# Gates of the experts spread to all partitions by transfers through outside memory, in a kernel of attention and expert layers

## The chip, the cores and the metric

One core of one Trainium2 chip runs the whole program. Its engines work side by side and wait for each other by semaphores: TensorE multiplies matrices (PE in the profile; its loads of the stationary operand are PEld), VectorE (DVE), ScalarE (ACT) and GpSimd (POOL) work on elements, SyncE (SP) issues transfers. ScalarE and GpSimd issue some transfers too. The metric is the device time in microseconds of one execution.

## The reference

The input is x, 8 elements of 256 tokens with 128 channels, and a context of 256 tokens with 64 channels for each. Two layers run over it. Both have attention, over the element itself and over its context, with 16 heads (8 channels per head in the first layer, 32 in the second), and then a layer of experts. The part that the change touches is the expert layer. Cut to it, with `m` = 0 for the first layer and 1 for the second:

```python
logits = xn @ router_W + router_b          # xn: x normalised; 15 experts (m=0), 64 experts (m=1)
w      = softmax(logits), kept for the 3 (m=0) or 8 (m=1) largest, 0 elsewhere
h_e    = relu(xn @ W1[e] + b1[e])          # m=0, 128 hidden units for each expert; silu for m=1, 32 units
out    = sum over e of w[:, e] * (h_e @ W2[e] + b2[e])
out   += shared(xn)                        # m=0: one expert of 128 units; m=1: two of 256
x      = x + out
```

## The kernel before, in words

An element's 256 tokens are two tiles of 128. Activations are kept transposed, channels on partitions and tokens along the free side, in 31 buffers called pages. The eight banks of PSUM take the results of TensorE.

All experts are computed for all tokens, and the gate, which is 0 for most, is multiplied in. Work goes in steps of 128 hidden units. For the first layer one step is one expert: 15 routed steps and a shared one. For the second layer four experts of 32 units stand under each other in one step: 16 routed steps and 4 shared. So an element has 31 routed and 5 shared steps, and eight elements have 248 routed and 40 shared ones.

The names of the steps of an expert stage, as they stand in `chain` and as functions further down, are these. `ro` is the router's product on TensorE, `r1`, `r2`, `r3` on VectorE and `rx` on ScalarE make the gates, with tokens on partitions. `ct` turns them, so that experts are on partitions. `cshi` (ScalarE) copies them to the tile `CS` rounded to float32r, and `cslo` (VectorE) puts what rounding left into rows further down of `CS`. `mf` adds the experts' second bias into the bank of the sum, four products. `pair` (GpSimd) issues the transfer of two steps' weights from outside memory. `eu` (TensorE) is the up-projection of one step (line 1279, one float32 product which the trace counts as two), and behind it in the same bank the spreading product (line 1285): a matrix of zeros and ones, `pick`, times `CS`, which puts the gate of the step's expert on each of its 128 hidden units. `ea` (ScalarE) applies the function, `eg` (VectorE) multiplies by the gates, and `ed` (TensorE, line 1292) is the down-projection that adds to the bank of the sum.

Nothing runs in program order of elements. A planner (`Plan`) takes all steps of all eight elements with their durations, the steps they wait for and the buffers they take and give, and at each point lets the engine that can start first take the ready step with the lowest rank. The rank is a step's earliest time in its own element, plus the element's offset (`OFFSETS`), plus a bias by name (`BIAS`); a change of ScalarE's function table costs a penalty. A step with `late` is a transfer that lands so much later than its issue ends. What comes out is a fixed order for each engine; at run time the engines only follow it and wait.

## Time and profile before

| what | us |
|---|---|
| median of 3 runs | 1127.83 |
| lowest and highest run | 1127.49, 1128.85 |
| the profiled execution | 1131.19 |
| its span, first to last instruction | 1129.5 |
| TensorE busy | 1012.7 |
| VectorE busy | 718.9 |
| ScalarE busy | 667.6 |
| GpSimd busy | 340.3 |

The profile comes from one execution with its own time, 1131.19 us. Busy time of TensorE is the union of its products, which overlap each other. Line numbers are those of the kernel before. In the chain of waits each stretch of time is put down to the instruction, the transfer or the sequencer (SPq, ACTq) that everything else waited for.

### The profile page before, as it was taken

How to read it: one execution, taken by the hardware profiler on the slowest of the kernel's cores; microseconds unless marked ns; L12 is line 12 of the kernel's file. 1: busy time of each engine (PE TensorE's matmuls, PEld its weight loads, DVE VectorE, ACT ScalarE, POOL GpSimd, SP SyncE). 2: the span in 40 equal slices, each digit the busy share in tenths (PEclk: the TensorE clock that was granted, in tenths of full speed). 3: DMA queues.
4: the chain of work that ended last, by engine and by line, in shares of the span. 5: the costliest groups of instructions: out<-in, count | busy, mean ns of one | idle time of the engine just before them, and what ended most of it. 6: DMA issues, size and time to landing. Idle time of an engine off the chain costs nothing.

```text
span 1129.5 us, 24370 instructions
## 1 busy us (share of the span) xinstructions
PE 1012.7 (90%) x9564; PEld 791.3 (70%) x9564; DVE 718.9 (64%) x1968; ACT 667.6 (59%) x1448; POOL 340.3 (30%) x566
## 2 busy tenths in 40 slices
PE   5668969998989899999999869889999999999988
PEld 4346657577668667779876747756887778877877
DVE  6665765867837885766754945495656656565442
ACT  4445545575575556764776378347666658566543
POOL 6122322323422512442422116133242343202221
PEclk9686969999999899999999989999999999999998
DMA  6423173164164525264246503624362360742332
GB/s 245 140 94 122 43 180 106 42 183 107 46 171 133 125 55 122 59 155 122 62 111 178 172 12 88 198 67 105 85 166 63 91 159 26 186 91 77 99 96 63
DMA packets 46739, 125.53 MB, mean 111 GB/s; under 512 B 12704, under 2 KB 17824, under 8 KB 46368
## 3 DMA queue, kind: packets, MB, share of 16 engines
q1 hardware_dynamic: 34336, 85.69, 28.8%
q0 software_dynamic: 11520, 37.76, 11.7%
q8 instruction: 76, 1.25, 0.5%
q10 hardware_dynamic: 768, 0.53, 0.2%
q14 instruction: 39, 0.32, 0.1%
HBM read 59.44 MB, written 13.11 MB: 64 GB/s over the span
## 4 chain that ended last, share of the span: by engine, by line
PE 49%; DVE 20%; DMA 11%; ACT 9%; SPq 6%; issue 2%; ACTq 1%; POOL 1%; POOLq 0%; DVEq 0%
PE bank L1292 9%; PE bank L1279 9%; DVE t_negmax L1668 8%; ACT t_probs L1473 5%; DMA t_pair<-in_pieces 5%; SPq L807 4%; PE bank L1164 3%; PE bank L1343 3%; DVE t_negmax L1667 3%; PE bank L1127 3%; PE bank L1215 2%; PE bank L1190 2%; PE bank L1285 2%; DMA t_slot1q<-t_page 2%; PE bank L1386 2%
## 5 line engine op out<-in xcount | busy, mean ns | idle before, releaser
L1473 ACT ACTIVATE t_probs<-bank 128x512 f32<-128x512 f32 (+1 forms) x512 | 254.7, 591 | 64.5 <-PE bank L1152 40.0
L1668 DVE TENSOR_REDUCE t_negmax<-bank 128x2 f32<-128x512 f32 x384 | 245.3, 684 | 38.9 <-PE bank L1127 27.1
L1523 ACT ACTIVATE t_page<-bank,t_resident 128x256 f32<-128x256 f32 x288 | 131.9, 477 | 144.7 <-PE bank L1285 125.3
L1771 DVE TENSOR_TENSOR t_page<-bank,t_page 128x256 f32<-128x256 f32 x248 | 101.2, 422 | 141.3 <-ACT t_page L1523 136.0
L1279 PE MATMUL bank<-t_page,t_pair 128*128 128x256 f32 x576 | 176.4, 400 | 15.6 <-DMA t_pair<-in_pieces 14.2
L1292 PE MATMUL bank<-t_pair,t_page 128*128 128x128 f32 x1152 | 158.3, 278 | 3.5 <-DVE t_page L1771 3.1
L1292 PEld LDWEIGHTS bank<-t_pair,t_page 128*128 128x128 f32 x1152 | 143.9, 192 | 14.5 <-DVE t_page L1771 5.9
L994 POOL DMA_DIRECT2D t_pair<-in_pieces x144 | 79.7, 556 | 180.1 <-PE bank L1292 179.7
L884 POOL TENSOR_TENSOR t_rstd<-t_ve,t_minus_half 128x2 f32<-128x2 f32 x80 | 56.6, 710 | 231.7 <-DVE t_ve L1599 160.4
L1285 PE MATMUL bank<-t_CS,t_pick 128*128 128x256 f32 x248 | 120.4, 485 | 0.0
L1279 PEld LDWEIGHTS bank<-t_page,t_pair 128*128 128x128 f32 x576 | 92.5, 199 | 27.6 <-DMA t_pair<-in_pieces 18.0
L1127 PE MATMUL bank<-t_slot1k,t_slot1q 96*128 96x256 f32 x512 | 93.9, 308 | 5.8 <-DMA t_slot1k<-t_stage_hi 3.3
L1164 PE MATMUL bank<-t_slot1q,t_slot1k 128*128 128x256 f32 x512 | 90.0, 306 | 5.4 <-DMA t_slot1q<-t_page 3.4
L1127 PEld LDWEIGHTS bank<-t_slot1k,t_slot1q 96*128 96x128 f32 x512 | 71.3, 192 | 18.8 <-DMA t_slot1k<-t_stage_hi 5.8
L1164 PEld LDWEIGHTS bank<-t_slot1q,t_slot1k 128*128 128x128 f32 x512 | 70.3, 194 | 17.7 <-issue 5.2
L1480 ACT ACTIVATE t_page<-bank 128x256 f32<-128x256 f32 x128 | 50.4, 407 | 54.4 <-PE bank L1190 36.8
L1667 DVE TENSOR_REDUCE t_negmax<-bank 128x3 f32<-128x384 f32 x128 | 64.5, 551 | 20.9 <-PE bank L1112 20.5
L1343 PE MATMUL bank<-t_probs,t_sum_lhs 128*32 128x256 f32 x1024 | 67.1, 383 | 1.1 <-ACT t_probs L1473 1.0
L1215 PE MATMUL bank<-t_probs,t_V 128*32 128x256 f32 (+3 forms) x1024 | 65.4, 385 | 2.0 <-ACT t_probs L1473 0.9
L963 POOL TENSOR_SCALAR_AFFINE_SELECT t_probs<-t_probs 128x512 f32<-128x512 f32 x64 | 39.1, 633 | 87.4 <-ACT t_probs L1473 87.4
L1190 PE MATMUL bank<-t_probs,t_V 128*32 128x128 f32 (+1 forms) x1280 | 58.9, 317 | 0.4 <-DVE t_page L1680 0.2
L1444 ACT ACTIVATE t_stage_hi<-bank 128x512 fp32r<-128x512 f32 x64 | 37.6, 596 | 35.0 <-PE bank L1301 27.1
(160 smaller groups left out, 1693.1 us busy)
## 6 DMA issues: line engine op xcount, KB each, us to landing
t_pair<-in_pieces POOLq DMA_DIRECT2D x144, 256.0 KB, 3.6
t_slot1q<-t_stage_hi SPq DMA_DIRECT2D x128, 128.0 KB, 2.6
t_slot1k<-t_stage_hi SPq DMA_DIRECT2D x128, 128.0 KB, 2.5
t_slot1q<-t_stage_lo SPq DMA_DIRECT2D x64, 128.0 KB, 2.7
t_slot1k<-t_stage_lo SPq DMA_DIRECT2D x64, 128.0 KB, 2.5
hold<-t_stage_hi SPq DMA_DIRECT2D x28, 256.0 KB
t_slot0q<-hold SPq DMA_DIRECT2D x12, 512.0 KB, 4.3
t_slot0k<-hold SPq DMA_DIRECT2D x12, 512.0 KB, 5.1
```

Of the source, the lines that this page charges most:

```text
L1127: ins = pe.matmul(dst[:, t * S:(t + 1) * S], q[:, t * P:(t + 1) * P], k[:, :], start=True, stop=True)
L1164: ins = pe.matmul(dst[:, t * S:(t + 1) * S], k[:, t * P:(t + 1) * P], q[:, :], start=True, stop=True)
L1215: ins = pe.matmul(dst[32 * j:32 * j + wide, q0:S], v[:, at:at + wide], e[:, j, t * S:t * S + S - q0], start=t == 0, stop=t == T - 1, tile_ ...
L1279: ins = pe.matmul(dst[:, 0:S], expert(b, m, e)[:, 0:C], page(b, "xT", (1, 6)[m])[:, :], start=True, stop=True)
L1285: ins = pe.matmul(dst[:, S:2 * S], lhs, CS[m][:, :], start=True, stop=True)
L1292: ins = pe.matmul(bank(b, "moe", m)[:, t * C:(t + 1) * C], page(b, "G", m, e)[:, t * P:(t + 1) * P], expert(b, m, e)[:, C:2 * C], start=Fa ...
L1343: ins = pe.matmul(dst[HR * x:HR * (x + 1), 0:S], sum_lhs[:, j, :], e[:, x, t * S:(t + 1) * S], start=j == 0 and t == 0, stop=j == 3 and t ...
L1473: return act.activation(probs[inst("probs", b, a, h // 4)][:, h % 4, 0:n], bank(b, "sb", a, h)[:, 0:n], ACT.Exp, scale=scale)
L1523: return act.activation(page(b, "G", m, e)[:, :], bank(b, "eu", m, e)[:, 0:S], f, bias=col(bias, e, 1))
L1667: return dve.tensor_reduce(to[:, :, x], src[:, 0:3 * P].rearrange("p (t n) -> p t n", n=P), AX.X, ALU.max, negate=True)
L1668: return dve.tensor_reduce(to[:, 0:T, x], src[:, :].rearrange("p (t n) -> p t n", t=T), AX.X, ALU.max, negate=True)
L1771: return dve.tensor_tensor(g[:, :], bank(b, "eu", m, e)[:, S:2 * S], g[:, :], ALU.mult)
```

## The change

The spreading products, their matrices and the low part of the gates go. `CS` is now plain float32. A new step `gw` on SyncE writes it to outside memory (`gates_out`, 15 or 64 rows of 256). A new step `gb` on GpSimd reads two steps' gates back, each row repeated for all partitions that need it (128 for a first-layer expert, 32 for a second-layer expert), into one of four new buffers `gates`. `eg` now takes the gates from there. There are 8 such reads for each stage, 128 in all, and 16 writes. `eu` no longer waits for the gates or for `mf`; the first `ed` does. `mf` is two float32 products. A bank is free again after `ea`. There are five buffers for weights instead of four, and 4 instead of 5 banks for either kind of scores. The second layer's experts are put in another order, so that the rows of one read lie side by side. All offsets and biases are other numbers, and the order of all engines is planned anew.

```diff
--- before.py
+++ after.py
@@ -62,14 +62,12 @@
-         "V0": 2, "V1": 2, "negmax": 4, "rr": 2, "pair": 4, "norm": 16, "front": 1, "hold": 2, "turn": 1, "A": 5, "B": 5}
-MOST = 9
+         "V0": 2, "V1": 2, "negmax": 4, "rr": 2, "pair": 5, "gate": 4, "norm": 16, "front": 1, "hold": 2, "turn": 1, "A": 4, "B": 4}
+MOST = 7
-OFFSETS = [0, 8239, 24478, 40717, 56957, 75196, 88435, 94675]
+OFFSETS = [0, 17866, 35732, 51598, 69464, 87330, 105196, 123062]
...
@@ -79,7 +77,7 @@
-STICK = 2000
+STICK = 3000
@@ -88,7 +86,7 @@
-BY_DMA = ("load", "weights", "store", "out0", "back0", "stack1", "rows", "pair")
+BY_DMA = ("load", "weights", "store", "out0", "back0", "stack1", "rows", "pair", "gw", "gb")
@@ -154,20 +152,22 @@
-        add("ACT", "cshi", (m,), 270, [("ct", (m,))])
-        add("DVE", "cslo", (m,), 448, [("cshi", (m,))], give=[("bank", ("ct", m))])
+        add("ACT", "cshi", (m,), 270, [("ct", (m,))], give=[("bank", ("ct", m))])
+        add("SP", "gw", (m,), 600, [("cshi", (m,))], late=2200)
+        for g in range((NROUTED[m] + 1) // 2):
+            add("POOL", "gb", (m, g), 560, [("gw", (m,))], take=[("gate", (m, g))], late=3000)
-            add("POOL", "pair", (m, g), 530, [("ro", (m,))], take=[("pair", (m, g))], late=2800)
-        add("PE", "mf", (m,), 460, [("cslo", (m,))], take=[("bank", ("moe", m))])
+            add("POOL", "pair", (m, g), 530, [("ro", (m,))], take=[("pair", (m, g))], late=3300)
+        add("PE", "mf", (m,), 435, [("cshi", (m,))], take=[("bank", ("moe", m))])
-            add("PE", "eu", (m, e), 432 + 117 * routed, [("pair", (m, e // 2)), ("mf", (m,)), ("tc", (n,))],
+            add("PE", "eu", (m, e), 432, [("pair", (m, e // 2)), ("tc", (n,))],
-            add("ACT", "ea", (m, e), 360, [("eu", (m, e))], give=[] if routed else [("bank", ("eu", m, e))],
+            add("ACT", "ea", (m, e), 360, [("eu", (m, e))], give=[("bank", ("eu", m, e))],
-                add("DVE", "eg", (m, e), 335, [("ea", (m, e))], give=[("bank", ("eu", m, e))])
-            add("PE", "ed", (m, e), 446, [("eg" if routed else "ea", (m, e))] ,
+                add("DVE", "eg", (m, e), 335, [("ea", (m, e)), ("gb", (m, e // 2))], give=[("gate", (m, e // 2))])
+            add("PE", "ed", (m, e), 446, [("eg" if routed else "ea", (m, e))] + ([] if e else [("mf", (m,))]),
@@ -581,10 +577,13 @@
-        CS = [sb(f"CS{m}", [P, S], F32R) for m in (0, 1)]
+        CS = [sb(f"CS{m}", [P, S]) for m in (0, 1)]
+        gates = several("gate", [P, 2, S])
+
+        gates_out = [nc.dram_tensor(f"gates{m}", (NEXPERTS[m], S), F32).ap() for m in (0, 1)]
         def sem(name):
@@ -596,7 +595,8 @@
-        s_b2hi = [sem(f"high_part_of_b2{m}") for m in (0, 1)]
+        s_gates_out = sem("gates_written")
+        s_gates = [sem(f"gates{k}") for k in range(POOLS["gate"])]
@@ -666,6 +666,10 @@
+            if name == "gw":
+                return s_gates_out, 16 * PLAN.place["gw", key]
+            if name == "gb":
+                return s_gates[PLAN.inst["gate", key]], 16 * PLAN.nth["gate", key]
@@ -817,12 +821,17 @@
+            def gw(b, m):
+                for s, v in still(sp, "cshi", b, m):
+                    sp.wait_ge(s, v)
+                sp.dma_start(gates_out[m][:, :], CS[m][0:NEXPERTS[m], :]).then_inc(s_gates_out, 16)
+
             def store(b):
@@ -852,9 +861,7 @@
             def fill_later():
-                    pool.memset(CS[m][:, :].bitcast(F32), 0.0)
-                wide = lambda at: ident[:, at:at + E1].unsqueeze(2).to_broadcast([P, E1, HR])
-                pool.tensor_tensor(pick1[:, :, :], wide(0), wide(E1), ALU.add)
+                    pool.memset(CS[m][:, :], 0.0)
@@ -993,7 +1000,20 @@
+            def gb(b, m, g):
+                for s, v in still(pool, "gw", b, m):
+                    pool.wait_ge(s, v)
+                k = inst("gate", b, m, g)
+                vacated(pool, "gate", b, m, g)
+                if m == 0:
+                    n = min(2, E0 - 2 * g)
+                    src = gates_out[0][2 * g:2 * g + n, :].unsqueeze(0).to_broadcast([P, n, S])
+                    pool.dma_start(gates[k][:, 0:n, :], src).then_inc(s_gates[k], 16)
+                else:
+                    src = gates_out[1][8 * g:8 * g + 8, :].rearrange("(j c) n -> j (c n)", c=2).unsqueeze(1).to_broadcast([4, HR, 2 * S])
+                    pool.dma_start(gates[k][:, :, :].rearrange("p c n -> p (c n)"), src).then_inc(s_gates[k], 16)
+
@@ -1254,15 +1274,14 @@
             def mf(b, m):
-                for s, v in still(pe, "cslo", b, m):
-                    pe.wait_ge(s, v)
+                if first(pe, f"weights{m + 1}"):
+                    pe.wait_ge(s_w[m + 1], 16 * (m + 1))
-                    for x, part in enumerate((b2hi[m], b2lo[m])):
-                        ins = pe.matmul(dst[:, t * C:(t + 1) * C], CS[m][:, t * P:(t + 1) * P], part[:, :], start=t == 0 and x == 0,
-                                        stop=False, skip_group_check=True)
+                    ins = pe.matmul(dst[:, t * C:(t + 1) * C], CS[m][:, t * P:(t + 1) * P], col(("eb2", "fb2")[m]), start=t == 0,
+                                    stop=False, skip_group_check=True)
             def expert(b, m, e):
@@ -1273,17 +1292,8 @@
-                if m == 1 and first(pe, "filled1"):
-                    pe.wait_ge(s_fill1, 1)
-                ins = pe.matmul(dst[:, 0:S], expert(b, m, e)[:, 0:C], page(b, "xT", (1, 6)[m])[:, :], start=True, stop=True)
-                if e < NROUTED[m]:
-                    if m == 0:
-                        lhs = pick0[:, e:e + 1].to_broadcast([P, P])
-                    else:
-                        lhs = pick1[:, 4 * e:4 * e + 4, :].rearrange("p e d -> p (e d)")
-                    ins = pe.matmul(dst[:, S:2 * S], lhs, CS[m][:, :], start=True, stop=True)
-                return ins
+                return pe.matmul(dst[:, 0:S], expert(b, m, e)[:, 0:C], page(b, "xT", (1, 6)[m])[:, :], start=True, stop=True)
             def ed(b, m, e):
@@ -1509,10 +1519,8 @@
-                if first(act, ("b2hi", m)):
+                if first(act, "filled1"):
-                    act.wait_ge(s_w[m + 1], 16 * (m + 1))
-                    act.activation(b2hi[m][:, :], col(("eb2", "fb2")[m]), ACT.Copy).then_inc(s_b2hi[m], 1)
             def ea(b, m, e):
@@ -1755,20 +1761,13 @@
-            def cslo(b, m):
-                for s, v in still(dve, "cshi", b, m):
-                    dve.wait_ge(s, v)
-                if first(dve, ("b2lo", m)):
-                    dve.wait_ge(s_b2hi[m], 1)
-                    dve.tensor_tensor(b2lo[m][:, :], col(("eb2", "fb2")[m]), b2hi[m][:, :].bitcast(F32), ALU.subtract)
-                ne, to = NEXPERTS[m], (32, 64)[m]
-                return dve.tensor_tensor(CS[m][to:to + ne, :], bank(b, "ct", m)[0:ne, 0:S], CS[m][0:ne, :].bitcast(F32), ALU.subtract)
-
             def eg(b, m, e):
+                for s, v in still(dve, "gb", b, m, e // 2):
+                    dve.wait_ge(s, v)
-                return dve.tensor_tensor(g[:, :], bank(b, "eu", m, e)[:, S:2 * S], g[:, :], ALU.mult)
+                return dve.tensor_tensor(g[:, :], gates[inst("gate", b, m, e // 2)][:, e % 2, :], g[:, :], ALU.mult)
             def rc(b, n):
@@ -1861,17 +1859,18 @@
-    cols["fb1"] = np.concatenate([a["L1_ffn_b1"].reshape(NR1, P), a["L1_ffn_sb1"].reshape(-1, P)]).T
-    cols["fb2"] = np.concatenate([a["L1_ffn_b2"], a["L1_ffn_b2"]])
+    quads = [8 * g + 2 * j + c for g in range(NR1 // 2) for c in range(2) for j in range(4)]
+    cols["fb1"] = np.concatenate([a["L1_ffn_b1"][quads].reshape(NR1, P), a["L1_ffn_sb1"].reshape(-1, P)]).T
+    cols["fb2"] = _pad_rows(a["L1_ffn_b2"])
-    w1 = np.concatenate([a["L1_ffn_w1"].reshape(NR1, 4, C, 32).transpose(0, 2, 1, 3).reshape(NR1, C, P),
+    w1 = np.concatenate([a["L1_ffn_w1"][quads].reshape(NR1, 4, C, 32).transpose(0, 2, 1, 3).reshape(NR1, C, P),
-    w2 = np.concatenate([a["L1_ffn_w2"].reshape(NR1, P, C), a["L1_ffn_sw2"].reshape(4, P, C)])
+    w2 = np.concatenate([a["L1_ffn_w2"][quads].reshape(NR1, P, C), a["L1_ffn_sw2"].reshape(4, P, C)])
```

The first expert stage of the first element shows what the planner does with it. On TensorE before, from the bias products (`t_b2hi`, `t_b2lo`) to the first up-projection:

```order
L1264 MATMUL bank<-t_b2hi,t_CS 128x128
L1264 MATMUL bank<-t_b2lo,t_CS 128x128
L1264 MATMUL bank<-t_b2hi,t_CS 128x128
L1264 MATMUL bank<-t_b2lo,t_CS 128x128
L1215 MATMUL bank<-t_probs,t_V 32x256 x4
L1215 MATMUL bank<-t_probs,t_V 32x128 x4
L1138 MATMUL bank<-t_ident,t_negmax 8x128 x2
L1152 MATMUL bank<-t_slot1q,t_slot1k 128x256 x8
L1279 MATMUL bank<-t_page,t_pair 128x256
```

In the changed kernel, from the transpose of the gates (`t_expl`) to the first down-projections (line 1302; up-projections are line 1296, the bias product 1283):

```order
L1049 MATMUL bank<-t_ident,t_expl 15x128 x2
L1296 MATMUL bank<-t_page,t_pair 128x256 x2
L1283 MATMUL bank<-t_resident,t_CS 128x128 x2
L1296 MATMUL bank<-t_page,t_pair 128x256 x8
L1158 MATMUL bank<-t_ident,t_negmax 8x128 x2
L1172 MATMUL bank<-t_slot1q,t_slot1k 128x256 x8
L1235 MATMUL bank<-t_probs,t_V 32x256 x4
L1235 MATMUL bank<-t_probs,t_V 32x128 x4
L1235 MATMUL bank<-t_probs,t_V 32x256 x4
L1235 MATMUL bank<-t_probs,t_V 32x128 x4
L1049 MATMUL bank<-t_ident,t_ctx 64x128 x2
L1302 MATMUL bank<-t_pair,t_page 128x128 x16
```

Ten up-projections now stand ahead of the first down-projection, with five steps of other kinds behind them.

The last expert stage, of the eighth element, begins with the router (`128x64`). On TensorE before:

```order
L1248 MATMUL bank<-t_resident,t_page 128x64 x2
L1029 MATMUL bank<-t_ident,t_expl 64x128 x2
L1264 MATMUL bank<-t_b2hi,t_CS 128x128
L1264 MATMUL bank<-t_b2lo,t_CS 128x128
L1264 MATMUL bank<-t_b2hi,t_CS 128x128
L1264 MATMUL bank<-t_b2lo,t_CS 128x128
L1279 MATMUL bank<-t_page,t_pair 128x256
L1285 MATMUL bank<-t_CS,t_pick 128x256
```

And in the changed kernel, from the router to the end:

```order
L1268 MATMUL bank<-t_resident,t_page 128x64 x2
L1296 MATMUL bank<-t_page,t_pair 128x256
L1049 MATMUL bank<-t_ident,t_expl 64x128 x2
L1296 MATMUL bank<-t_page,t_pair 128x256 x9
L1283 MATMUL bank<-t_resident,t_CS 128x128 x2
L1302 MATMUL bank<-t_pair,t_page 128x128 x20
L1296 MATMUL bank<-t_page,t_pair 128x256 x4
L1302 MATMUL bank<-t_pair,t_page 128x128 x2
L1296 MATMUL bank<-t_page,t_pair 128x256 x6
L1302 MATMUL bank<-t_pair,t_page 128x128 x18
```

One up-projection has moved ahead of the transpose and nine ahead of the bias product; no step of another element is left between.

GpSimd in the same stage, before, from its last-but-one reciprocal root (`t_rstd`) on:

```order
L884 TENSOR_TENSOR t_rstd<-t_ve,t_minus_half 128x2
L955 TENSOR_TENSOR t_page<-t_page,t_resident 128x256
L994 DMA t_pair<-in_pieces 128x512 x6
L884 TENSOR_TENSOR t_rstd<-t_ve,t_minus_half 128x2
L955 TENSOR_TENSOR t_page<-t_page,t_resident 128x256
L994 DMA t_pair<-in_pieces 128x512 x16
```

In the changed kernel, from its last reciprocal root on:

```order
L891 TENSOR_TENSOR t_rstd<-t_ve,t_minus_half 128x2
L962 TENSOR_TENSOR t_page<-t_page,t_resident 128x256
L1001 DMA t_pair<-in_pieces 128x512 x5
L1014 DMA t_gate<-gates 128x1x512 x7
L1001 DMA t_pair<-in_pieces 128x512
L1014 DMA t_gate<-gates 128x1x512
L1001 DMA t_pair<-in_pieces 128x512 x4
```

The reads of the gates (`t_gate`) stand in the same queue as the pairs, and the sixth pair of the stage is behind seven of them.

## Rows read from the trace of the kernel before

**Rows 1.** The page, busy time of each engine, share of the span, instructions.

```profile
PE 1012.7 (90%) x9564; PEld 791.3 (70%) x9564; DVE 718.9 (64%) x1968; ACT 667.6 (59%) x1448; POOL 340.3 (30%) x566
```

**Rows 2.** Busy time in two stretches, TensorE's granted clock, transfers.

```profile
core 0: us, PE busy (x) PEld busy (x) DVE busy (x) ACT busy (x) POOL busy (x), PEclk, DMA share, GB/s
0.00:100.00 100.00, 66.46 (x614) 41.12 (x615) 65.86 (x177) 46.97 (x113) 34.19 (x54) 0.79 0.45 159
100.00:1100.00 1000.00, 922.30 (x8809) 728.94 (x8807) 643.98 (x1768) 609.26 (x1313) 302.91 (x506) 0.98 0.41 108
```

**Rows 3.** The page, chain that ended last: shares by engine, then by line.

```profile
PE 49%; DVE 20%; DMA 11%; ACT 9%; SPq 6%; issue 2%; ACTq 1%; POOL 1%; POOLq 0%; DVEq 0%
PE bank L1292 9%; PE bank L1279 9%; DVE t_negmax L1668 8%; ACT t_probs L1473 5%; DMA t_pair<-in_pieces 5%; SPq L807 4%; PE bank L1164 3%; PE bank L1343 3%; DVE t_negmax L1667 3%; PE bank L1127 3%; PE bank L1215 2%; PE bank L1190 2%; PE bank L1285 2%; DMA t_slot1q<-t_page 2%; PE bank L1386 2%
```

**Rows 4.** The page, costliest groups: count, busy us, mean ns, idle time before.

```profile
L994 POOL DMA_DIRECT2D t_pair<-in_pieces x144 | 79.7, 556 | 180.1 <-PE bank L1292 179.7
L884 POOL TENSOR_TENSOR t_rstd<-t_ve,t_minus_half 128x2 f32<-128x2 f32 x80 | 56.6, 710 | 231.7 <-DVE t_ve L1599 160.4
L1285 PE MATMUL bank<-t_CS,t_pick 128*128 128x256 f32 x248 | 120.4, 485 | 0.0
```

**Rows 5.** Timeline, TensorE: one up-projection with spreading, two without; start, length.

```profile
1087.22 0.59 PE L1279 MATMUL bank<-t_page,t_pair 128*128 128x256 f32 x2
...
1087.77 0.61 PE L1292 MATMUL bank<-t_pair,t_page 128*128 128x128 f32 x4
...
1093.62 1.03 PE L1279 MATMUL bank<-t_page,t_pair 128*128 128x256 f32 x4
1094.49 1.50 PE L1292 MATMUL bank<-t_pair,t_page 128*128 128x128 f32 x12
```

**Rows 6.** Waits of TensorE: us in total, times, longest.

```profile
PE bank L1264 <- DVE t_CS L1765: 2.2, 3, 0.9
```

**Rows 7.** Timeline, VectorE: 128 elements from PSUM, then from SBUF.

```profile
1098.58 0.29 DVE L1727 TENSOR_TENSOR t_logits<-bank,t_resident 128x128 f32<-128x128 f32 x1
...
1099.87 0.29 DVE L1742 TENSOR_TENSOR t_left<-t_left,t_logits 128x128 f32<-128x128 f32 x1
```

**Rows 8.** Timeline of the last expert stage, its start and its end.

```profile
1101.68 0.41 PE L1029 MATMUL bank<-t_ident,t_expl 128*64 128x128 f32 x2 [3.14 <-DVE t_expl L1754]
1102.13 0.38 ACT L1516 ACTIVATE t_CS<-bank 64x256 fp32r<-64x256 f32 x1 [1.86 <-PE bank L1029]
...
1103.01 0.47 PE L1264 MATMUL bank<-t_b2hi,t_CS 128*128 128x128 f32 x1 [0.92 <-DVE t_CS L1765]
...
1105.10 1.05 PE L1279 MATMUL bank<-t_page,t_pair 128*128 128x256 f32 x2
...
1106.17 1.05 PE L1279 MATMUL bank<-t_page,t_pair 128*128 128x256 f32 x2
...
1125.51 1.16 PE L1292 MATMUL bank<-t_pair,t_page 128*128 128x128 f32 x8
```

**Rows 9.** Transfers: the page's issues, then the time to landing of line 823.

```profile
t_pair<-in_pieces POOLq DMA_DIRECT2D x144, 256.0 KB, 3.6
...
DMA to landing us min/median/max: 1.8/2.0/3.8
```

**Rows 10.** The chain in order of time: start, length, what held it.

```profile
252.18 7.94 DMA t_pair<-in_pieces
...
470.79 1.28 ACT L1473
...
551.87 4.21 DMA t_pair<-in_pieces
...
949.95 1.28 ACT L1473
```

**Rows 11.** Waits of GpSimd, the longest in total.

```profile
POOL t_pair L994 <- PE bank L1292: 179.7, 85, 11.6
```

**Rows 12.** The page, transfer queue of GpSimd: packets, MB, share.

```profile
q0 software_dynamic: 11520, 37.76, 11.7%
```

19 lines of the change are left out of this document (5 added, 14 removed).

## The prediction

> **What bounds the kernel now.** I read the page's first table first [rows 1]: TensorE is busy 1012.7 of 1129.5 us, VectorE 718.9, ScalarE 667.6, GpSimd 340.3. The stretches [rows 2] then show where TensorE isn't full. In the first 100 us it is busy 66.5 us at a mean granted clock of 0.79; from 100 to 1100 us it is busy 922.3 of 1000 at 0.98. So over nine tenths of the run TensorE's own stream is the bound, and its start is a latency chain. The chain of waits [rows 3] gives TensorE 49%, VectorE 20%, transfers 11% and ScalarE 9%; the expert products L1292 and L1279 have 9% each, the spreading product L1285 2%, the reads of expert weights 5%. The reader should see that the lines the change removes are on this chain, but hold little of it, and that weight reads are on it already: VectorE's lines there are maxima of scores, which the change leaves alone.
>
> **The spreading products.** 248 of them go (15 + 16 routed steps, eight elements). One shows 485 ns [rows 4], but products overlap, so that is not its price. In the timeline [rows 5] an up-projection with its spreading product takes from 1087.22 to 1087.77, 0.55 us; two bare ones (the shared experts) take from 1093.62 to 1094.49, 0.435 us each. The difference is 0.115 us, times 248 is 28.5 us. The lower bound is the line's share of the chain, 2% of 1129.5, or 22.6 us: only this is certain to have been on the path. I take 25, between the two. The bias product (L1264) goes from four products to two float32 ones, each of which the trace counts twice, so four passes stay, with 0 between -1 and +1. VectorE loses 16 subtractions L1765 of 0.42 us, 6.7 us. TensorE waited 2.2 us for them [rows 6]: I take -2. The gate multiply L1771 (422 ns) now reads SBUF twice instead of PSUM once. On 128 elements both kinds take 0.29 us (L1727 from PSUM, L1742 without it [rows 7]), so it stays at 0.42: 0, between -0.1 and +0.1 us each, on an engine with 36% of slack.
>
> **The gates' new road.** Before, gates were ready for TensorE 1.3 us after their transpose began (1101.68, copy, subtraction, 1103.01 [rows 8]). Now: transpose and copy end at 0.83 us; SyncE writes them to outside memory (nearest row: the store of 128 KB, 2.0 us to landing, 1.8 to 3.8 [rows 9]); GpSimd reads them back spread (nearest row: a weight pair of the same 256 KB, 3.6 us [rows 9]); the multiply takes 0.42. In sum about 7 us until a down-projection can start. The order answers: in it ten up-projections, which no longer wait for gates, stand between (5 weight buffers instead of 4), 10 x 0.435 = 4.35 us, with the bias product of about 0.45, so 4.8. The rest must come from other elements' steps of about 0.4 us. Counting steps in the order between transpose and first down-projection of all 16 expert stages: the last has 0 others, two have 5, one has 8, three have 10, one 12, one 13, the other seven 26 or more; one of the two with 5 is the last but one. So only the last stage is short, by 2.2 us, and I add 0.8 for jitter: +3. The bounds: 0, and +46 if a read takes as long as the longest weight read on the chain, 7.94 us [rows 10] (worked out under the rivals).
>
> GpSimd issues 128 reads more. An issue is 556 ns [rows 4], 71 us on an engine that waits 179.7 us for buffers at such issues alone [rows 11]. Behind a read that waits for its gates stand pairs, reciprocal roots (80, 710 ns) and mask selects, and VectorE's norms wait for the roots. Cover is the idle time, price 0, and up to the length of one write and read (5.6 us) where a root stands behind. The engines of the queues move 32.5 MB more (120 reads of 256 KB, 8 of 128): at 37.76 MB per 11.7% [rows 12] that is 10.1 points on a mean of some 41% [rows 2]. Alone in an expert stage, a pair and a gate read are 0.92 us of all engines each (11.7% of 1129.5 over 144), 1.84 per two experts, against 1.75 us of products: just bound by transfers, which costs 10 x 0.1, or 1 us, in the last stage. It is inside the +3.
>
> **The last stage.** From its transpose to its last product before: 1101.68 to 1126.67, 25.0 us, of which the first five up-projections ran at half clock (1.07 us each [rows 5, 8]). After: 7.0 us, then 20 down-projections of 0.44 and ten up-projections of 0.435, 13.2 us, one wait of about 1 us for the sixth pair and 1 us of half clock: 22. This gain of 3 is part of the 25 above, not another.
>
> **The order made anew.** The offsets of elements and all biases are other numbers. ScalarE's order has 75 table loads where it had 50: 25 x 1.283 us, 32 us on an engine at 59%. On the chain [rows 10] I find 9 of the 50 after the start, 18%, so 25 more cost 4.5 x 1.28, about +6; bounds 0 and +32. The order of the start is nearly the same (the router of the first element is TensorE's step 80 after, 77 before).
>
> **Sum.** -25 - 2 + 6 + 3 = -18. The profiled execution took 1131.2 us (span 1129.5, 1.7 around it), 3.4 above the median 1127.8. So 1113 for such an execution, and about 1110 for the median.
>
> **A rule against it.** The trace has no read of four rows of outside memory into 128 partitions; the second layer's 64 gate reads are that. If a transfer's work is split by the slower outer dimension, they use 4 engines: a pair's 0.92 us of data becomes 3.7, landing 3.6 + 2.75 = 6.35 us. Of second-layer stages, the last is then short by 5.0 instead of 2.2 and the one before by 3.0: +6, result 1116. The Trainium skill, page "DMA: Bandwidth & Descriptors", section "Why a DMA increments its semaphore by 16 and not by 1", says that the number of engines divides the outer dimension of both sides, so 4 here, while GpSimd's direct copies are sometimes spread over 16 all the same; no row of before shows which. The skill's page "GPSIMD Engine Reference", section "Key points", also has GpSimd contend with VectorE instructions that read SBUF twice, which the 248 multiplies will now do; by it GpSimd could lose up to 248 x 0.42 x 0.37, 39 us (0.37 is its busy share with the new reads), of an engine that is idle in the rest, and the sum stays.
>
> **Rivals.**
> - *All is hidden*: neither loads nor gates end last anywhere; -27, 1101. For it: ScalarE and GpSimd have slack. Against: 9 of 50 loads were on the chain.
> - *Four engines*, above: 1116. For it: the shape of the source. Against: no row; every pair has 128 rows on both sides, so the trace doesn't test it.
> - *Table loads on the path*: half of the 25, +16 instead of +6: 1120; all, 1136. For it: the attention's exponentials (L1473) are 5% of the chain. Against: the 18% above.
> - *Slow gate reads (slower)*: 128 partitions read the same 2 KB, where a pair reads 256 KB of different addresses. If such a read lands after 7.9 us, the road is 11.3 us: short by 6.5 with 0 others, 4.5 twice (5 others), 3.3 (8), 2.5 three times (10), 1.7 and 1.3: 29 us. Then four gate buffers give 8 experts per 8.9 us, 1.11 us each against 0.875, in the five stages with seven or fewer foreign steps inside, 15 experts each: 17 us. Together 46: -27 + 6 + 46 = +25, 1153. For it: weight reads of 4.2 to 7.9 us stand on the chain [rows 10]. And the order is planned for a landing of 3.0 us after the issue, so it holds no cover for more. Against: the long ones waited in line, the median is 3.6. It decides from a landing of about 6.5 us: there the shortfalls reach the 21 us that the other terms give.
>
> **How the numbers follow.** Forecast (1103 to 1115) 0.40; all hidden 0.13; four engines 0.12; loads 0.11; slow reads 0.24. No change is 1125.6 to 1130.1 (0.2%, what a measurement of this kernel can tell). Slower are the slow reads and a third of the loads' case: 0.28; between cases of both signs 0.05; faster 0.67. The range runs from 1094, below the hidden case by the 28.5 and some luck of the order, to 1150, which leaves out half of the slow reads. The likeliest case's own range is 1103 to 1115.
>
> **What would show it.** TensorE busy below 1000 us, L1285's group gone, two experts taking 1.75 us where they follow each other. Gate reads landing in 3.6 us, for both layers alike; 6 for the second alone shows four engines, 7 and above for both shows slow reads, with TensorE's down-projections waiting on the multiply or the multiply on the gate tile. ScalarE with 75 loads and about 32 us more. If TensorE's waits for ScalarE in attention grow by over 10 us, the loads were mispriced. I am wrong if the gates are among the first waits of TensorE, or if the order leaves TensorE idle in the middle of the run, which the sum doesn't price.

## The result and the profile after

The changed kernel takes **1215.07 us** (median of 4 runs, 1207.40 to 1216.94), the kernel before 1128.34 us beside it (4 runs, 1127.49 to 1132.08). The ratio is 1.0749, with a 95% interval of 1.0695 to 1.0803. The prediction of 1110 us is wrong, in its sign and beyond its range; even its slow rival, 1153, is 62 us short. A run more than 1.5% above the fastest of its kernel counts as slow (below, 1167.91 and 1144.88): medians and ranges hold it, ratios leave it out.

The page of the changed kernel, busy time of each engine, then the chain of waits by engine and by line:

```profile
span 1214.9 us, 24175 instructions
PE 1023.3 (84%) x9316; PEld 790.7 (65%) x9316; DVE 715.9 (59%) x1949; ACT 692.9 (57%) x1471; POOL 416.8 (34%) x693
...
PE 36%; DMA 26%; SPq 13%; DVE 12%; ACT 8%; issue 3%; POOL 1%; ACTq 0%; POOLq 0%; DVEq 0%
SPq L811 9%; PE bank L1302 7%; DMA t_pair<-in_pieces 6%; PE bank L1296 6%; DMA t_slot1k<-t_stage_hi 5%; DMA t_gate<-gates 5%; ACT t_probs L1483 4%; SPq L785 3%; DVE t_negmax L1674 3%; DMA gates<-t_CS 3%; PE bank L1147 2%; PE bank L1184 2%; PE bank L1235 2%; DMA t_ctx<-in_ctx 2%; DMA hold<-t_stage_hi 2%
```

Set these against [rows 1, 3]. TensorE does 248 products less and is still busy 10.6 us longer; it idles 191.6 us instead of 116.8. The chain is no longer TensorE's: 49% became 36%, transfers went from 11% to 26%, and SyncE's queue, which issues transfers, from 6% to 13%. The gates' own road (t_gate, and the write to gates) is 8% of it. But the pairs are there too, and so are t_slot1k, the operands of the attention scores, to which the change does nothing at all.

The two stretches, cut as in [rows 2]: length, busy time of each engine, granted clock, share of the transfer engines.

```profile
0.00:100.00 100.00, 72.64 (x640) 45.55 (x640) 65.98 (x174) 50.60 (x119) 30.97 (x54) 0.80 0.46 162
100.00:1200.00 1100.00, 939.75 (x8620) 735.80 (x8620) 646.92 (x1768) 638.02 (x1344) 385.79 (x639) 0.92 0.49 129
```

The start is as before. After it TensorE's granted clock, a mean of stretches at 2.4 GHz (1.00) and at 1.2 GHz (0.50), is 0.92, not 0.98. Idle time and longer products come together: TensorE is busy longer with less work. The transfer engines are 49% busy on average; whoever looks at that mean alone sees no shortage.

The transfers: the two main queues (packets, MB, share), then issues with their median time to landing, first of the changed kernel and then of the one before (its rows that the first section did not show).

```profile
q1 hardware_dynamic: 35216, 86.33, 26.9%
q0 software_dynamic: 33792, 70.37, 20.8%
...
t_pair<-in_pieces POOLq DMA_DIRECT2D x144, 256.0 KB, 4.8
t_gate<-gates POOLq DMA_DIRECT2D x120, 256.0 KB, 5.7
t_slot1q<-t_stage_hi SPq DMA_DIRECT2D x128, 128.0 KB, 3.7
t_slot1k<-t_stage_hi SPq DMA_DIRECT2D x128, 128.0 KB, 4.1
```

```profile
t_slot1q<-t_stage_hi SPq DMA_DIRECT2D x128, 128.0 KB, 2.6
t_slot1k<-t_stage_hi SPq DMA_DIRECT2D x128, 128.0 KB, 2.5
```

GpSimd's queue moved 37.76 MB before [rows 12] and moves 70.37 now. The bytes came out as predicted. What was not predicted stands in the other rows: a pair lands after 4.8 us instead of 3.6 [rows 9], a score operand after 4.1 instead of 2.5. These landings have become a third to two thirds longer. How much of that is due to the reads, and how much to the new order, the page can't say; the kernel without reads, below, can.

The two layers' gate reads do not behave alike. Changed kernel, by source line: first the first layer's read, then the second layer's, each with what waited for it, and the time to landing (least, median, longest).

```profile
L1011 POOL DMA_DIRECT2D t_gate<-gates x64: 536/536/603, 100.3 to 897.0; - x64
...
  DVE t_page L1770: 16.4, 8
...
DMA to landing us min/median/max: 3.2/4.2/9.6
L1014 POOL DMA_DIRECT2D t_gate<-gates x64: 677/684/757, 483.7 to 1193.6; - x64
...
  DVE t_page L1770: 49.6, 22
...
DMA to landing us min/median/max: 4.9/7.1/17.9
```

The first layer's source begins with 128 repeats (stride 0), the second layer's with 4 rows. The second lands after 7.1 us and costs GpSimd 684 ns to issue instead of 536. This is the shape of which the prediction said that no row of before shows it.

A piece of the chain in order of time (start, length, what held it) shows how bad it gets where such reads follow each other:

```profile
919.63 3.90 DMA gates<-t_CS
...
923.82 2.12 POOL t_gate L1014 x3
925.95 13.75 DMA t_gate<-gates
...
939.78 0.77 DVE t_page L1770 x2
...
940.84 0.67 POOL t_gate L1014
941.51 14.08 DMA t_pair<-in_pieces
955.63 2.08 PE bank L1296 x4
```

The last of three gate reads takes 13.75 us to land. Then a pair, 256 KB into 128 partitions as ever, takes 14.08 us behind the gate reads on the same queue; the longest on the chain of before was 7.94 [rows 10]. And TensorE's own waits (us in total, times, longest), after and then before:

```profile
PE bank L1296 <- DMA t_pair<-in_pieces: 39.1, 18, 5.9
PE bank L1147 <- DMA t_slot1k<-t_stage_hi: 22.8, 15, 7.1
```

```profile
PE bank L1279 <- DMA t_pair<-in_pieces: 14.2, 12, 2.9
```

### The profile page after: what moved, and what is told of

The parts are those of the page before. It is cut to its first block, busy times and chain, and to the rows that moved or that the text cites. A ratio compares the mean times of both kernels' runs of the same rounds, so it can differ in the third digit from the quotient of the medians.

```text
span 1214.9 us, 24175 instructions
## 1 busy us (share of the span) xinstructions
PE 1023.3 (84%) x9316; PEld 790.7 (65%) x9316; DVE 715.9 (59%) x1949; ACT 692.9 (57%) x1471; POOL 416.8 (34%) x693
## 3 DMA queue, kind: packets, MB, share of 16 engines
q0 software_dynamic: 33792, 70.37, 20.8%
HBM read 91.95 MB, written 13.75 MB: 87 GB/s over the span
## 4 chain that ended last, share of the span: by engine, by line
PE 36%; DMA 26%; SPq 13%; DVE 12%; ACT 8%; issue 3%; POOL 1%; ACTq 0%; POOLq 0%; DVEq 0%
SPq L811 9%; PE bank L1302 7%; DMA t_pair<-in_pieces 6%; PE bank L1296 6%; DMA t_slot1k<-t_stage_hi 5%; DMA t_gate<-gates 5%; ACT t_probs L1483 4%; SPq L785 3%; DVE t_negmax L1674 3%; DMA gates<-t_CS 3%; PE bank L1147 2%; PE bank L1184 2%; PE bank L1235 2%; DMA t_ctx<-in_ctx 2%; DMA hold<-t_stage_hi 2%
## 5 line engine op out<-in xcount | busy, mean ns | idle before, releaser
L1674 DVE TENSOR_REDUCE t_negmax<-bank 128x2 f32<-128x512 f32 x384 | 240.2, 683 | 77.9 <-PE bank L1147 64.6
L1296 PE MATMUL bank<-t_page,t_pair 128*128 128x256 f32 x576 | 167.7, 423 | 51.6 <-DMA t_pair<-in_pieces 39.1
L1531 ACT ACTIVATE t_page<-bank,t_resident 128x256 f32<-128x256 f32 x288 | 125.8, 476 | 111.6 <-PE bank L1296 110.0
L1770 DVE TENSOR_TENSOR t_page<-t_gate,t_page 128x256 f32<-128x256 f32 x248 | 99.9, 438 | 143.9 <-ACT t_page L1531 77.4
L1302 PE MATMUL bank<-t_pair,t_page 128*128 128x128 f32 x1152 | 163.5, 289 | 15.2 <-DVE t_page L1770 15.1
L1302 PEld LDWEIGHTS bank<-t_pair,t_page 128*128 128x128 f32 x1152 | 152.6, 203 | 24.5 <-DVE t_page L1770 17.7
L1296 PEld LDWEIGHTS bank<-t_page,t_pair 128*128 128x128 f32 x576 | 109.4, 208 | 80.1 <-DMA t_pair<-in_pieces 47.7
L1014 POOL DMA_DIRECT2D t_gate<-gates x64 | 44.4, 696 | 109.6 <-DVE t_page L1770 64.9
L1235 PE MATMUL bank<-t_probs,t_V 128*32 128x256 f32 (+4 forms) x1024 | 66.8, 387 | 3.8 <-ACT t_page L1531 1.6
L1645 DVE TENSOR_TENSOR t_stage_lo<-bank,t_stage_hi 128x512 fp32r<-128x512 f32 x64 | 43.2, 684 | 45.3 <-ACT t_stage_hi L1454 45.1
L970 POOL TENSOR_SCALAR_AFFINE_SELECT t_probs<-t_probs 128x512 f32<-128x512 f32 x64 | 39.1, 633 | 89.4 <-ACT t_probs L1483 89.4
```

Source lines behind the costliest of these rows:

```text
L1235: ins = pe.matmul(dst[32 * j:32 * j + wide, q0:S], v[:, at:at + wide], e[:, j, t * S:t * S + S - q0], start=t == 0, stop=t == T - 1, tile_ ...
L1296: return pe.matmul(dst[:, 0:S], expert(b, m, e)[:, 0:C], page(b, "xT", (1, 6)[m])[:, :], start=True, stop=True)
L1302: ins = pe.matmul(bank(b, "moe", m)[:, t * C:(t + 1) * C], page(b, "G", m, e)[:, t * P:(t + 1) * P], expert(b, m, e)[:, C:2 * C], start=Fa ...
L1531: return act.activation(page(b, "G", m, e)[:, :], bank(b, "eu", m, e)[:, 0:S], f, bias=col(bias, e, 1))
L1674: return dve.tensor_reduce(to[:, 0:T, x], src[:, :].rearrange("p (t n) -> p t n", t=T), AX.X, ALU.max, negate=True)
L1770: return dve.tensor_tensor(g[:, :], gates[inst("gate", b, m, e // 2)][:, e % 2, :], g[:, :], ALU.mult)
```

## The experiments

The theory after this reading was: the reads don't hurt by their own lateness, but by what they do to all other transfers, and of that the four-row shape holds a large part. The rivals were the road itself (TensorE waits for gates), the new order with its table loads, and, within the theory, bytes against shape.

### The second layer's reads with their 32 repeats outermost (the spread reads)

```
-  ....rearrange("(j c) n -> j (c n)", c=2).unsqueeze(1).to_broadcast([4, HR, 2 * S])
+  ....rearrange("(j c) n -> j (c n)", c=2).unsqueeze(0).to_broadcast([HR, 4, 2 * S])
```

The source then begins with the 32 repeats instead of the 4 rows. The hidden units of the four experts of a step are interleaved over the partitions, and w1, w2 and b1 of the second layer are laid out to match, so the result is the same.

> The changed kernel with one thing different: the hidden units of the four experts of a second-layer step are interleaved over the partitions (weights laid out to match), so that the 64 second-layer gate reads have an outer dimension of 32 instead of 4 on the source side. Theory CROWDING (the 64 reads use few transfer engines, and everything that shares those waits behind them): these reads land in about the first layer's 4.2 us instead of 7.1, score-operand copies (3.6 to 4.1 us) and weight pairs (4.8) fall back towards 2.6 and 3.6, and the time falls by 40 us or more, to 1175 or below. Rival ROAD (the chain copy, write, read, multiply is too long whatever the engines): the reads land sooner, time falls by 10 to 20. Rival ORDER (the new order is bad by itself): the reads land sooner, time stays within 10 us of 1215.

Measured: 1158.96 us (1150.22 to 1167.91), ratio 1.0257 (1.0201 to 1.0313). The issue and the landing of the same read, and the queue:

```profile
L1014 POOL DMA_DIRECT2D t_gate<-gates x64: 536/556/614, 484.8 to 1141.1; - x64
...
DMA to landing us min/median/max: 2.7/3.8/8.9
...
q0 software_dynamic: 21504, 70.27, 20.5%
...
t_pair<-in_pieces POOLq DMA_DIRECT2D x144, 256.0 KB, 4.8
...
t_slot1k<-t_stage_hi SPq DMA_DIRECT2D x128, 128.0 KB, 4.1
...
PE bank L1296 <- DMA t_pair<-in_pieces: 20.7, 19, 2.5
```

The landing of these reads is 3.8 us instead of 7.1, and the kernel is 56 us faster. So the shape costs about 56 us, 0.88 a read, and 33 are still missing. The queue has 12288 packets fewer, 192 for each of the 64 reads, and 0.10 MB less, so these packets are of 8 bytes each; what carries the gates is unchanged. Could those small packets be the cost? The queue's packets took 20.8% of 1214.9 us and take 20.5% of 1157.6, 253 and 237 us of all engines: by this estimate 0.24 us for each of the 64 reads, where the landing differs by 3.3.

In the last expert stage there are moments in which only gate reads of the second layer are moving, in both kernels. Window, busy time of each engine, granted clock, share of the 16 transfer engines, GB/s: first two windows with four rows outermost, then one with 32 repeats.

```profile
1184.00:1185.00 1.00, 0.00 (x0) 0.00 (x0) 0.00 (x0) 0.00 (x0) 1.00 (x2) 1.00 0.31 91
1188.00:1192.00 4.00, 4.00 (x17) 3.70 (x18) 1.66 (x5) 0.00 (x0) 1.36 (x2) 0.50 0.51 170
```

```profile
1135.50:1137.50 2.00, 0.27 (x1) 0.27 (x2) 0.75 (x3) 0.00 (x0) 0.31 (x1) 0.91 0.94 311
```

With several four-row reads issued, the engines are 31% and 51% busy; the spread reads fill them to 94%. That bears out that each four-row read uses few engines.

The expectation had one part that missed. Pairs and score operands were to fall back towards 3.6 and 2.6 us. Their medians stayed where they were, 4.8 and 4.1 us. What fell are the long ones: the longest pair from 14.1 to 10.4 us, TensorE's longest wait for one from 5.9 to 2.5, and its waits for pairs from 39.1 us in total to 20.7. TensorE idles 153.9 us instead of 191.6.

### No reads at all

```
-  pool.dma_start(gates[k][:, 0:n, :], src).then_inc(s_gates[k], 16)
+  pool.memset(gates[k][:, :, :], 1.0).then_inc(s_gates[k], 16)
```

> The changed kernel without its 128 gate reads: GpSimd sets the gate tile to one (2 KB in each partition, about the time of an issue) in the place of each read, so the spread of the gates is left out; the write stays, and the order is the same. ORDER: still above 1190. CROWDING or ROAD: about 1100 to 1115, since the sum of the prediction without gate latency gives 1107. The difference to 1215 is what the reads cost in all.

This kernel leaves the gates out: every gate is 1. Measured: 1109.98 us (1107.03 to 1114.85), ratio 0.9862 (0.9819 to 0.9906). All else of the change, order and table loads included, is in this kernel, and GpSimd spends 64.2 us in the fills where it would have issued. Its page: TensorE and its chain, and the transfers.

```profile
PE 984.8 (89%) x9316; PEld 760.8 (69%) x9316; DVE 716.3 (65%) x1949; ACT 692.3 (63%) x1471; POOL 400.7 (36%) x693
...
PE 46%; DMA 15%; DVE 14%; ACT 11%; SPq 10%; issue 3%; POOL 1%; ACTq 1%; POOLq 0%; DVEq 0%
...
t_pair<-in_pieces POOLq DMA_DIRECT2D x144, 256.0 KB, 4.3
t_slot1q<-t_stage_hi SPq DMA_DIRECT2D x128, 128.0 KB, 2.6
t_slot1k<-t_stage_hi SPq DMA_DIRECT2D x128, 128.0 KB, 3.1
```

This is the time that was forecast for the whole change; by the expectation the same sum without the gates' latency gives 1107, so to hit 1110 is in part luck. The 128 reads cost 105 us. In spans, 1214.9 less 1105.3 is 109.6 us, of which 71.1 are TensorE's idle time (191.6 less 120.5) and 38.5 the longer busy time of the same products (1023.3 less 984.8), at a mean granted clock of 0.912 where it is 0.948 here.

The rows of the transfers show one thing more. Without a single gate read, and with the transfer engines 41% busy from 100 to 1090 us as in the kernel before, a pair lands after 4.3 us and not 3.6, and a score operand (t_slot1k) after 3.1 and not 2.5. So of the longer landings of the changed kernel a part, 0.7 of 1.2 us for pairs and 0.6 of 1.6 for t_slot1k, came without the reads: with the new order or, less likely for their 0.6 MB, with the writes of the gates.

### Reads that nobody waits for, in both shapes

The reads are issued as before, but the multiply takes a slice of resident weights in place of the gates:

```
-  return dve.tensor_tensor(g[:, :], gates[...][:, e % 2, :], g[:, :], ALU.mult)
+  return dve.tensor_tensor(g[:, :], W[:, S * (e % 2):S * (e % 2) + S], g[:, :], ALU.mult)
```

Each read waits for the earlier one in its buffer, and each element's gates have a place of their own in outside memory. These kernels, and those of the next section, leave the gates out of the product.

> The changed kernel with all 128 gate reads issued as they are, but nobody on VectorE waits for them: the multiply takes a slice of the resident weights in their place (the gates are left out of the product), and the reads only wait for the one before in their buffer. The road is gone, the traffic stays. CROWDING: most of the loss stays, above 1170, with the copies of score operands still at 3.6 us or more. ROAD: falls to 1125 or below, with transfers as slow as now. ORDER: within 10 us of 1215.

> The kernel of the run before (nobody waits for the gate reads, multiply by a slice of the weights) with the interleaved layout, so the second layer's reads have outer dimension 32. CROWDING by few engines: at least 30 us below the run before, near the run without reads. If the sheer bytes (33 MB more) are the cost and not the few engines: within 10 us of the run before.

Measured: 1209.54 us with four rows (1199.32 to 1210.68; 1.0711, 1.0656 to 1.0766), and 1158.34 spread (1157.30 to 1165.44; 1.0290, 1.0246 to 1.0335). Against 1215.07 and 1158.96 with the waits: waiting for gates costs some 5 us in the one shape, with intervals that overlap, and nothing that shows in the other. The shape again costs 51. The spread kernel was expected near the one without reads, and stays 48 us above it: the rest is not the shape. One wait was not clean: in the four-row kernel GpSimd waits 19.9 us for the earlier read of the same buffer, so the 5 us may be low. TensorE's first waits there:

```profile
L1299 PE MATMUL bank<-t_page,t_pair 128*128 128x256 f32 x576 | 166.7, 421 | 72.6 <-DMA t_pair<-in_pieces 63.0
...
L1150 PE MATMUL bank<-t_slot1k,t_slot1q 96*128 96x256 f32 x512 | 98.7, 320 | 33.3 <-DMA t_slot1k<-t_stage_hi 33.1
```

With nobody waiting for gates, TensorE waits longer for pairs, 63.0 us instead of 39.1. So the delay comes with the transfer, not with its use.

### Half and a quarter of the bytes, spread

```
-  pool.dma_start(gates[k][...], src)
+  pool.dma_start(gates[k][...][:, 0:256], src[:, :, 0:256])
```

The quarter takes 0:128. Everything else is the spread kernel in which nobody waits.

> The kernel with interleaved layout whose gate reads nobody waits for (1158 us), with each of the 128 reads moving one row of 256 gates (1 KB) per partition instead of two; the gates are left out of the product. Runs so far: 1158 with all bytes, 1110 with no reads. If BYTES are the cost (33 MB through the transfer engines and SBUF), half of 48 us goes: 1130 to 1140. If the cost is PER READ (issue on GpSimd, 128 descriptors, place in the queue), at most 10 us go: 1148 or above.

> The same with 512 B per partition, a quarter of the bytes. BYTES: 1118 to 1126. PER READ: 1145 or above. If both count, the line through all bytes, half and quarter doesn't end at 1110 for zero bytes, and what is left there is the price per read.

Measured: 1136.61 us for half (10 runs, 1124.72 to 1144.88; 1.0054, 1.0017 to 1.0091), 1126.80 for a quarter (10 runs, 1119.39 to 1133.64; 0.998, 0.9944 to 1.0016). With the fill as the zero point that makes a row: 1110.0 without reads, 1126.8 with a quarter (+8.4 MB), 1136.6 with half (+16.8 MB), 1158.3 with all (+32.5 MB). From a quarter to a half is 1.17 us per MB, from a half to all 1.38. Carried back, the bytes of the quarter would be some 10 us of its 17, and about 7 us would be left for the 128 reads whatever their size. That split is extrapolated, and the noise doesn't bear it: by the ratios, which set each kernel against the one before beside it, the steps are 0.0118, 0.0074 and 0.0236, with intervals of about 0.004 either way. What stands is that the loss goes with the bytes. The page of the quarter:

```profile
t_pair<-in_pieces POOLq DMA_DIRECT2D x144, 256.0 KB, 4.3
...
t_slot1k<-t_stage_hi SPq DMA_DIRECT2D x128, 128.0 KB, 3.3
t_gate<-gates POOLq DMA_DIRECT2D x128, 64.0 KB, 3.1
```

### The numbers of the order, alone and exchanged

The spread kernel planned with the offsets, biases and limits of before (58 table loads instead of 75), and the kernel before planned with those of after (57 instead of 50):

```
-OFFSETS = [0, 17866, 35732, 51598, 69464, 87330, 105196, 123062]
+OFFSETS = [0, 8239, 24478, 40717, 56957, 75196, 88435, 94675]
```

(and the reverse; with them go the biases, MOST, STICK and the limits A and B on the banks for scores)

> The interleaved version of the changed kernel (1159 us, correct gates) planned with the offsets, biases, MOST, STICK and score-bank numbers of the kernel before: 58 table loads instead of 75. If the new order is a part of the loss under this traffic, it is faster than 1159 by 5 to 20 us; if the new numbers were right for the new steps, it is slower, 1165 to 1190. CROWDING says nothing of the sign, but that it stays above 1130.

> The kernel before, spreading products and all, planned with the new numbers (57 table loads instead of 50). What the new numbers do by themselves without new transfers. ORDER as a cause of loss: 1140 or more. If the numbers are as good as the old: within 6 us of 1127. The sum of the prediction had +6 for the order.

Measured: 1176.60 us (1174.14 to 1182.28; 1.0411, 1.0354 to 1.0469), against 1158.96 with the new numbers; and 1179.59 (1173.98 to 1181.31; 1.0438, 1.0382 to 1.0493), against 1127.73. A foreign set of numbers costs 18 and 52 us. The new ones are no gain of their own. By its expectation, 1140 or more for the second kernel makes the new order a cause of loss. That holds for the old steps; with the new steps the same numbers give 1110 without reads. Nor do table loads decide: 17 fewer stand beside 18 us more.

### Half the bytes in earnest: gates as bfloat16

```
-  gates = several("gate", [P, 2, S])
+  gates = several("gate", [P, 2, S], BF16)
```

with one more copy on ScalarE, which rounds the gates before they are written.

> The interleaved version with the gates written and read as bfloat16 (a second copy by ScalarE, 16 times about 0.37 us; the bias product keeps float32), and the same numbers of the planner: half of the bytes of the reads, with everything waited for, so real gates in the result. BYTES: by the half-byte run (1137 us without waits) and its zero price of the road, 1135 to 1145. If the road (copy, write, read) counts after all when it gets one copy longer: 1150 or more.

> The run before planned anew, with transfers' landing times given to the planner as measured in the half-byte run (3.0 for score operands, 3.7 for pairs, 2.9 and 2.7 us for gate reads behind their issue) and offsets and biases searched for them. Theory PLAN (part of the loss is that the order was made for transfers that land sooner than they do): 10 to 25 us below the run before, 1115 to 1130, perhaps below the kernel before. Rival: the loss is in transfers that can't be hidden, within 6 us of the run before.

Measured: 1144.68 us (1139.33 to 1148.95; 1.0185, 1.0138 to 1.0233) with after's numbers, 1124.03 (10 runs, 1117.36 to 1132.07; 0.999, 0.9952 to 1.0028) with landing times as measured and a fresh search of offsets and biases. Halving the bytes is worth 14 us by the medians in after's order, and less by the ratios (1.0257 and 1.0185, whose intervals overlap); new landing times and a search together give another 21.

### A new search, part by part

The last question was how much of the loss lies in an order planned for transfers that no longer exist: it reckons with a landing of 3.3 us for pairs and 3.0 for gates.

```
-LANDING = 2600
+LANDING = 3400
...
-  add("POOL", "gb", ..., late=3000)
+  add("POOL", "gb", ..., late=(3500, 3200)[m])
-  add("POOL", "pair", ..., late=3300)
+  add("POOL", "pair", ..., late=3900)
```

First the spread kernel with these times and a search of the numbers, then the times alone, then the search alone:

> The interleaved float32 version (1159 us) planned anew in the same way with the landing times under full traffic (3.4, 3.9, 3.5 and 3.2 us). PLAN: 1125 to 1145. Rival, transfers that can't be hidden: 1150 to 1165.

> The interleaved float32 version (1159 us) with the landing times of the planner set to those under traffic (score operands 3.4 instead of 2.6, pairs 3.9 instead of 3.3, gate reads 3.5 and 3.2 instead of 3.0), offsets and biases as in the change. Theory TIMES (the order was planned for transfers that land sooner than they do): 1125 to 1145. Rival SEARCH (any search over offsets and biases gives this): within 8 us of 1159.

> The interleaved version with the landing times as in the change and offsets and biases searched for as long as in the replanned run (1118 us). TIMES: stays at 1140 or above. SEARCH: 1110 to 1125.

Measured: both, **1117.96 us** (10 runs, 1111.42 to 1120.73; 0.991, 0.9876 to 0.9945); the times alone, 1158.16 (1156.10 to 1159.54; 1.0256, 1.0199 to 1.0314), which is no gain on 1158.96; the search alone, 1128.14 (10 runs, 1126.88 to 1131.78; 1.0003, 0.9971 to 1.0036). So a search gave back 31 us of the 41, and one with the measured times 10 more. The times alone were expected at 1125 to 1145 and gave nothing; the search alone came out between the two cases that were set down for it. The first of the three is faster than both kernels, and below its expected range. But each is the outcome of one search, and that is not a fine measure: with half the bytes, measured times and a search of its own, the bfloat16 kernel has 1124.03 us (ratio 0.9952 to 1.0028), and with all of them this one has 1117.96 (0.9876 to 0.9945). One short copy for each of 16 stages apart, the first of these has only less to move, and it is the slower by 6 us. So the luck of a search may well be worth some us, and how much of the 10 it is was not measured. Its page:

```profile
PE 992.4 (89%) x9316; PEld 762.2 (69%) x9316; DVE 712.6 (64%) x1949; ACT 683.6 (62%) x1464; POOL 408.5 (37%) x693
...
q0 software_dynamic: 21504, 70.27, 21.2%
...
L1295 PE MATMUL bank<-t_page,t_pair 128*128 128x256 f32 x576 | 155.0, 401 | 24.6 <-DMA t_pair<-in_pieces 20.1
...
L1146 PE MATMUL bank<-t_slot1k,t_slot1q 96*128 96x256 f32 x512 | 95.7, 315 | 14.8 <-DMA t_slot1k<-t_stage_hi 12.5
...
t_pair<-in_pieces POOLq DMA_DIRECT2D x144, 256.0 KB, 4.3
t_gate<-gates POOLq DMA_DIRECT2D x120, 256.0 KB, 4.1
t_slot1q<-t_stage_hi SPq DMA_DIRECT2D x128, 128.0 KB, 2.7
t_slot1k<-t_stage_hi SPq DMA_DIRECT2D x128, 128.0 KB, 3.9
```

It moves the same bytes through the same queue. A pair lands after 4.3 us instead of 4.8, TensorE waits 12.5 us for score operands instead of 25.6, and as long for pairs as before the search (20.1 and 20.7). Its busy time is back near the 984.8 of the kernel without reads: the granted clock from 100 to 1090 us is 0.97, where the spread kernel has 0.94.

Then the same effort for the other two kernels, so that the comparison is a fair one: the four-row shape, and the kernel before.

> The changed kernel itself (four source rows for a second-layer read, 1215 us), with landing times given as they are under its traffic (3.6, 4.2, gate reads 3.6 and 6.3 us) and numbers searched in the same way. If the four-row shape crowds few engines for everybody, it can't be planned away: 1150 to 1180. If it was only the lateness of known reads: 1120 to 1135.

> The kernel before with its own steps and landing times, offsets and biases searched for as long. If the new steps are worth their traffic, this stays above the 1118 of the replanned interleaved version: 1119 to 1128. If the search is what counted, it reaches 1118 or less, and the gate transfers gain nothing.

Measured: 1164.76 us (1158.50 to 1175.64; 1.0321, 1.0244 to 1.0398), and 1130.09 (10 runs, 1116.87 to 1133.26; 0.9984, 0.9944 to 1.0025). Four rows stay 47 us behind the spread reads in the best order found for each, so no order that was tried hides this shape. The kernel before gains nothing from the search, and ends just above the 1119 to 1128 that were expected. The spread and replanned kernel is 0.9% faster than it was; whether that is the worth of the new steps is not shown, since its interval (0.9876 to 0.9945) meets that of the searched kernel before (0.9944 to 1.0025), and each had one search. In the four-row kernel TensorE still waits most for pairs:

```profile
PE bank L1295 <- DMA t_pair<-in_pieces: 40.9, 12, 11.8
```

## Why the prediction was wrong, by its steps

**Spreading products, -25, and subtractions, -2: borne out.** TensorE was busy 1012.7 us; less 28 for the products that would be 985, and it is 984.8 in the kernel without reads. The subtractions were not measured apart. The multiply has 438 ns where it had 422, within the +-0.1 us that was allowed for.

**The gates' road, +3: right in size.** It is some 5 us by the unread kernels, within their noise. The writes land after 2.3 and 2.6 us (the two layers), the first layer's reads after 4.2, not far from the rows that were taken for them, 2.0 and 3.6. The step said that a miss would show as gates among TensorE's waits. They did come to stand on the chain with 5%, but where nobody waited for them the kernel was only 5 us faster, and TensorE waited longer for pairs.

**The engines' 32.5 MB, 1 us: the step that failed.** The text said "the engines of the queues move 32.5 MB more", reckoned 10 points on 41% [rows 2], asked only whether the last stage alone was bound by transfers, and put the answer inside the +3. The experiments give this term 48 us at the spread shape in the given order (1158.3 less 1110.0). The fault in the working is that mean share was read as room. The share itself came out near the forecast, 49% from 41. The trace of before held the warning: pairs stood on the chain with 5% at a median landing of 3.6 us [rows 3, 9], with pieces of 4.21 and 7.94 [rows 10]. So the delay was to be priced for 144 pairs and 384 score operands too, and not for the new reads alone. That the added reads meet the others in the stretches in which transfers crowd is the reading; how often they do was not counted.

**Four engines, +6: the right mechanism at a tenth of its size.** The rival forecast a landing of 6.35 us, 3.6 plus 2.75 for work that goes over 4 engines; it was 7.1, beside 3.8 for the same bytes in the other shape, a difference of 3.3. But it asked again only how late the gates come. The 64 reads cost 56 us, and 51 where nobody waits for them. By the Trainium skill, page "DMA: Bandwidth & Descriptors", section "Why a DMA increments its semaphore by 16 and not by 1", the slowest dimension of both sides sets the number of engines, 4 here. The traces agree: the landing times, and the 31% and 51% for which the engines were busy where only such reads were moving. The exception that it names, direct copies that get 16 engines all the same, did not show.

**Slow gate reads, the rival on the slower side: half right.** Its sign was right, with 24% on it, and it put the point of decision at a landing of 6.5 us. But it expected both layers slow for reading the same 2 KB from 128 partitions. The first layer does just that and lands after 4.2 us. And its mechanism, down-projections waiting for gates, is worth 5 us and not 46.

**The order made anew, +6 for 25 table loads: not contradicted, but too narrow.** The kernel without reads has all 75 loads and lands on the forecast, and TensorE's waits for ScalarE are 16.7 us in total beside 19.2 before; the +6 itself was not measured apart. What the step did not see is how much hangs on the order: a set of numbers in a foreign place costs 18 to 52 us, more than most terms of the sum, pairs land later under the new order without any gate read (4.3 us for 3.6), and a new search with measured times gave back 41 us of what the spread reads cost.

So the sum -18 described a kernel whose reads are free, and that kernel takes 1110 us. Left to the reads are 105: 48 for their bytes in this order, 51 to 56 for the shape, up to 5 for the road. All three are prices in the order as it was given; the kernel without reads was not searched anew, so what the bytes cost in the best order is not known.

**What stays open.** No view shows the single transfer engines: that four-row reads use few is seen in the share, that it is four of them is what the Trainium skill's page says, and was not seen. How the 48 us divide among pairs, score operands and the lower clock was not separated, nor was a price for each read whatever its size. The shape's 56 us are not traced to single waits: TensorE's waits for pairs fell by 18 us, for score operands they did not fall. The searches found better orders, and not the best.

## What to carry to other kernels

A transfer that is added beside others is priced by what it does to them: count the transfers that TensorE already waits for, give each the delay of the stretch, and only then look at the landing of the new one. Here one added read of 256 KB cost 0.38 us of the run even well spread, and saved 0.23 (28.5 us over 124 reads of two steps). It came out ahead in one order only, the one searched with landing times as measured, and there by 1%. And put a dimension of many rows first on both sides of a read, also when it is a broadcast; that alone was 56 us. When orders are found by search, search more than once before a difference of some us is given a cause.

## What the runs showed of the hardware

- A read of the same 256 KB into 128 partitions takes 7.1 us to land and 684 ns to issue with four source rows outermost, 3.8 us and 556 ns with 32 repeats outermost.
- While only such reads were moving, the transfer engines were 31% to 51% busy (91 to 170 GB/s) with four rows outermost and 94% (311 GB/s) with 32 repeats.
- That 128 partitions read the same 2 KB does not slow a read here: 4.2 us with the first layer's reads, in a kernel where a pair of different addresses takes 4.8.
- Landing times at a mean share of the transfer engines: pairs 3.6 us and t_slot1k 2.5 us at 41% before, 4.3 and 3.1 at 41% in the new order without reads, 4.8 and 4.1 at 49% with them.
- TensorE's granted clock differed between kernels: from 100 to 1100 us it was 0.98 before, from 100 to 1200 0.92 with the four-row reads; from 100 to 1090, 0.94 spread, 0.96 without reads, 0.97 spread and planned anew. At 0.92 the same products kept TensorE busy for 1023.3 us, at 0.96 for 984.8. It did not go by idle time alone: over the whole span the kernel before with the new numbers has 0.917 at 133.6 us idle, the spread kernel 0.931 at 153.9.
